# Cross-attention and routed experts on one core: expert tiles of the first three batches start before the last batch is routed

**Profiler page.** How to read it: one execution, slowest core, us unless ns; L and a number is a source line. 1 busy time by engine, 2 the same in 40 slices (tenths; PEclk the granted TensorE clock), 3 DMA queues, 4 the chain that set the end, 5 groups by cost and what they waited for, 6 DMA issues and landing times.

```text
span 151.9 us, 3521 instructions
## 1 busy us (share of the span) xinstructions
PE 136.2 (90%) x1203; PEld 112.5 (74%) x1203; DVE 89.9 (59%) x236; ACT 75.1 (49%) x185; POOL 65.4 (43%) x86
## 2 busy tenths in 40 slices
PE   5979868989999999999999899796959999999940
PEld 5958657758767877779666577485949999999940
DVE  0596985786658975789784675966711343433210
ACT  1545626667676466673647536201016555665700
POOL 7763003667863313333165333726400444554460
PEclk9999999999999999999999999999599999999995
DMA  4950000693945929669569450111143452000000
GB/s 125 234 151 0 5 1 0 221 289 120 325 103 195 306 74 310 165 165 286 144 195 289 99 184 0 37 39 69 69 121 115 136 137 85 9 25 29 19 0 0
DMA packets 20852, 18.52 MB, mean 122 GB/s; under 512 B 2915, under 2 KB 19088, under 8 KB 20836
## 3 DMA queue, kind: packets, MB, share of 16 engines
q1 hardware_dynamic: 18340, 15.94, 37.1%
q0 software_dynamic: 864, 1.58, 3.2%
q10 hardware_dynamic: 1632, 0.79, 2.1%
HBM read 8.10 MB, written 10.59 MB: 123 GB/s over the span
## 4 chain that ended last, share of the span: by engine, by line
PE 73%; DVE 9%; DMA 9%; issue 3%; ACT 2%; POOL 2%; SPq 0%; ACTq 0%; POOLq 0%
PE bank_pv L1080 9%; PE banks_s L1062 7%; PE banks_s L1232 5%; PE banks_s L1055 4%; PE bank_pv L1232 4%; PE bank_q L1248 4%; PE bank_misc L1248 4%; PE bank_misc L1093 4%; PE bank_pv L1084 4%; DMA wq_sb<-in_L_xattn_W_q_dram 3%; PE banks_s L1020 3%; PE banks_s L1024 3%; DVE maxima L708 2%; PE bank_misc L976 2%; PE bank_q L976 2%
## 5 line engine op out<-in xcount | busy, mean ns | idle before, releaser
L438 POOL TENSOR_TENSOR p_sum<-probs 128x512 f32<-128x512 f32 x16 | 20.7, 1291 | 41.8 <-ACT probs L563 35.9
L563 ACT ACTIVATE probs<-banks_s,mask_bias 128x512 f32<-128x512 f32 x32 | 21.3, 685 | 10.2 <-PE banks_s L1062 10.2
L708 DVE TENSOR_REDUCE maxima<-banks_s 128x4 f32<-128x1024 f32 x16 | 19.6, 1223 | 10.7 <-PE banks_s L1024 10.5
L1080 PE MATMUL bank_pv<-probs,v_sb 128*64 128x256 f32 x128 | 17.3, 392 | 0.0
L494 POOL DMA_INDIRECT out_dram<-a_place,probs x7 | 7.5, 1067 | 16.7 <-DVE a_place L936 16.7
L932 DVE COPY w_tile<-w_sb 128x516 f32 x15 | 6.4, 430 | 13.3 <-issue 7.9
L612 ACT ACTIVATE xsT<-banks_s 128x128 f32<-128x128 f32 x15 | 4.1, 277 | 20.0 <-PE banks_s L1222 20.0
L1080 PEld LDWEIGHTS bank_pv<-probs,v_sb 128*64 128x64 f32 x128 | 7.7, 136 | 4.5 <-ACT probs L563 0.4
L533 ACT ACTIVATE qk_hi<-bank_q 128x512 fp32r<-128x512 f32 x13 | 7.8, 598 | 5.3 <-PE bank_q L978 5.2
L702 DVE TENSOR_TENSOR qk_lo<-bank_q,qk_hi 128x512 fp32r<-128x512 f32 x13 | 8.9, 687 | 2.4 <-ACT qk_hi L533 2.1
L1055 PE MATMUL banks_s<-neg_rows,first_rows 64*128 64x512 f32 x32 | 8.0, 493 | 2.4 <-DVE maxima L708 1.4
(11 more groups left out here) (223 smaller groups left out, 339.4 us busy)
## 6 DMA issues: line engine op xcount, KB each, us to landing
routed<-pad SPq DMA_DIRECT2D x13, 642.5 KB, 6.8
w_sb<-in_L_ffn_W_dram SPq DMA_DIRECT2D x4, 768.0 KB, 6.9
rows<-routed SPq DMA_DIRECT2D x8, 128.5 KB, 2.1
w_sb<-in_L_ffn_W_dram SPq DMA_DIRECT2D x2, 512.0 KB, 5.5
probs<-routed SPq DMA_DIRECT2D x6, 128.5 KB, 2.2
x_sb<-in_x_dram SPq DMA_DIRECT2D x2, 256.0 KB, 4.7
ctx_sb<-in_ctx_dram ACTq DMA_DIRECT2D x2, 192.0 KB, 5.0
wq_sb<-in_L_xattn_W_q_dram ACTq DMA_DIRECT2D x1, 256.0 KB, 4.8
```

The source lines that it names most:

```text
L438: pool.tensor_tensor(p_sum[:, n % 2, :], probs[:, n % 2, 0, :], probs[:, n % 2, 1, :], ALU.add)\
L563: act.activation(probs[:, n % 2, jb, :].rearrange("p (k n) -> p k n", k=2), banks_s2[:, :, jb * S:(jb + 1) * S], ACT.Exp, bias=mask_bias[: ...
L708: dve.tensor_reduce(maxima[:, b, 2 * hp:2 * hp + 2, :].rearrange("p h n -> p (h n)"), banks_max(m)[:, :, :].rearrange("p k (n j) -> p (k n ...
L1080: pe.matmul(dst[DH * k:DH * (k + 1), 0:S], v_sb[:, b % 2, jb, h * DH:(h + 1) * DH], probs[:, n % 2, jb, k * S:(k + 1) * S], start=(jb == 0 ...
```

**Old kernel.**

| what | value |
|---|---|
| time, median of 3 (lowest to highest) | 153.97 us (153.73 to 154.14) |
| the profiled execution: its time, its span | 153.7 us, 151.9 us |
| TensorE busy | 136.2 us (90%) |
| VectorE, ScalarE, GpSimd busy | 89.9, 75.1, 65.4 us |
| chain that ended last | TensorE 73%, VectorE 9%, DMA 9% |
| scatter of a block to `routed` on GpSimd (L452) | x8, 1019 ns each |

**Reference program.**

```python
x = x + tanh(g_xattn) * attention(layernorm(x), ctx, mask)     # x (4, 256, 128), ctx (4, 256, 96), 8 heads of 64
n = layernorm(x)                                                # 1024 tokens of 128
indices = argmax(softmax(n @ Wr + br))                          # one of 8 experts
for i in range(8):
    xi = n * (indices == i)                                     # the other tokens are rows of zeros
    out += relu(xi @ W1[i] + b1[i]) @ W2[i] + b2[i]             # W1 128x512, W2 512x128
x = x + tanh(g_ffn) * out
```

**Patch.** The tiles are cut twice. After batch 2 is routed, six tiles (`FULL`) are cut from the counts of the first three batches, the full ones first and then those of the experts with most rows left; they are loaded and computed while the last batch is normalised, routed and scattered. What is left of each region, with the last batch behind it, is cut into 11 further tiles (`LATE`), so 17 tiles run instead of 15. The pieces of batch 2 (`ahead`) move to banks_s1 and to places between pairs 13 to 15; batch 1's pieces move with them. The two DMAs that bring a half batch's maxima into `neg_rows` are issued by ScalarE instead of SyncE. Results of the first six tiles go to `x_sb`, the others to `probs`; late tiles load into the place of `qk_hi`. The regions of `routed` are 128 rows longer. Not shown: new constants made by GpSimd, `place_first_tiles` (7 VectorE steps that turn `cut_n` into the rows of the six tiles), `experts_of` (3 steps, the former end of `cut`), `start_of_last` (3 steps), and `ahead_rank`, which ranks batch 2 as `rank` did and counts.

```diff
-    TILES = T // P + E - 1
-    ROWS = E * T + P
+    FULL = (B - 1) * S // P
+    LATE = max((T - full * P - (FULL - full) * -(-(((B - 1) * S) - full * P) // E) + E * (P - 1)) // P
+               for full in range(FULL + 1))
+    TILES = FULL + LATE
+    REGION = T + P
+    ROWS = E * REGION + P
...
+            if k == 0 and b == last:
+                uses += [("scores", ("values", b, 1)), ("maxima", ("max", b, 1)), ("maxima", ("xnT", b - 2))]
+            elif k == 0:
                 uses += [("scores", ("values", b, 1)), ("maxima", ("max", b, 1))] if here else []
             if k == 1:
-                uses += [("scores", ("xnT", b - 2)), ("maxima", ("logits", b - 2))] if b >= 2 else []
+                uses += [("scores", ("logits", b - 2))] if b == last else []
+                uses += [("scores", ("xnT", b - 2)), ("maxima", ("logits", b - 2))] if 2 <= b < last else []
             if k == 2:
-                uses += [("scores", ("project", b - 1) if done else ("x",))] if here else []
-                uses += [("maxima", ("rank", b - 2))] if b == last else []
-                uses += [("queries" if b < 0 else "maxima", ("max", b + 1, 0))] if ahead else []
+                uses += [("scores", ("project", b - 1) if done else ("x",))] if 0 <= b < last else []
+                uses += [("queries" if b < 0 else "maxima", ("max", b + 1, 0))] if more else []
+                uses += [("scores", ("rank", b - 2))] if b == last else []
             if k == 3:
                 rank_first = 2 <= b < last
                 uses += [("scores", ("rank", b - 2))] if rank_first else []
-                uses += [("attend" if rank_first else "scores", ("values", b + 1, 0))] if ahead else []
-                uses += [("scores", ("xnT", b - 1)), ("maxima", ("logits", b - 1))] if b == last else []
...
-                    half_n = 2 * b + half
-                    if half_n == 0:
-                        sp.wait_ge(s["rows_zeroed"], 1)
-                    if half_n >= MAX_SLOTS:
-                        sp.wait_ge(s["s2_ready"], 2 * (half_n - MAX_SLOTS + 1) * JB)
-                    for at in (0, DH):
-                        sp.dma_start(neg_rows[at:at + 1, half_n % MAX_SLOTS, :].bitcast(F32),
-                                     neg_max[:, half_n, :].bitcast(F32)).then_inc(row_set[half_n], 16)
...
-            start = tile_start(sp, 1)
+            start = tile_start(sp, 0)
+            sp.wait_ge(s["rows_sent"], 16 * last * IB)
+            load_tile(sp, 0, start)
+            for k in range(1, FULL):
+                load_tile(sp, k, tile_start(sp, k))
+            sp.wait_ge(s["tile_rows_ready"], 2)
+            start = tile_start(sp, FULL)
             sp.wait_ge(s["rows_sent"], 16 * NB)
-            load_tile(sp, 1, start)
-            for k in range(2, TILES):
+            load_tile(sp, FULL, start)
+            for k in range(FULL + 1, TILES):
...
+                if t == PAIRS - 2:
+                    norm(ahead)
+                    pool.wait_ge(s["xn_ready"], NB + (ahead + 1) * IB)
...
-                if k == 2 and b >= 1:
+                if k == 2 and 1 <= b < last:
                     norm(b - 1)
-                if k == 3 and b >= 2:
+                if k == 3 and 2 <= b < last:
                     send(b - 2)
-
+                if t == PAIRS - 2:
+                    send(ahead - 1)
+            send(ahead)
+            norm(last)
+            pool.wait_ge(s["xn_ready"], NB + (last + 1) * IB)
+            for k in range(FULL):
+                pool.wait_ge(tile_loaded[k], 16)
             for i in range(IB):
-                n = last * IB + i
-                pool.wait_ge(s["var_ready"], G + last + i + 1)
-                pool.tensor_tensor(rstd[:, n:n + 1], var_eps[:, n:n + 1], neg_half[:, 0:1], ALU.pow)\
-                    .then_inc(s["rstd_ready"], 1)
-                pool.wait_ge(s["rstd_ready"], G + last + i + 1)
-            send(last - 1)
-            for i in range(IB):
-                pool.wait_ge(s["slot_ready"], last + i + 1)
+                pool.wait_ge(s["slot_ready"], last + 1)
                 send_block(last * IB + i)
...
+                half_n = 2 * b + half
+                if half_n == 0:
+                    act.wait_ge(s["rows_zeroed"], 1)
+                if half_n >= MAX_SLOTS:
+                    act.wait_ge(s["s2_ready"], 2 * (half_n - MAX_SLOTS + 1) * JB)
+                emptied(act, "max", b, half)
+                for at in (0, DH):
+                    act.dma_start(neg_rows[at:at + 1, half_n % MAX_SLOTS, :].bitcast(F32),
+                                  neg_max[:, half_n, :].bitcast(F32)).then_inc(row_set[half_n], 16)
...
+            for a, z in ((0, FULL), (FULL, TILES)):
+                for k in range(a - 2, z):
+                    if k + 2 < z:
+                        keep_xs(k + 2)
+                    if k == -2:
+                        keep_last_xnT()
+                    if a <= k + 1 < z:
+                        relu(k + 1)
...
+            def cut_first_tiles():
+                dve.wait_ge(s["ahead_counts_made"], 1)
+                then_wait(dve.tensor_tensor(full[:, :, 0:FULL], counts[:, :, None].broadcast_to([P, E, FULL]),
+                                            steps_first[:, :, :], ALU.is_ge))
+                then_wait(dve.tensor_reduce(fulls[:, :], full[:, :, 0:FULL], AX.X, ALU.add))
+                then_wait(dve.scalar_tensor_tensor(out=key[:, :], in0=fulls[:, :], scalar=-float(P), in1=counts,
+                                                   op0=ALU.mult, op1=ALU.add))
+                then_wait(dve.tensor_tensor(longer[:, :, :], key[:, None, :].broadcast_to(square),
+                                            key[:, :, None].broadcast_to(square), ALU.is_gt))
+                then_wait(dve.tensor_tensor(longer_n[:, :, :], longer[:, :, :], fulls[:, None, :].broadcast_to(square),
+                                            ALU.add))
+                then_wait(dve.tensor_reduce(place_n[:, :], longer_n[:, :, :], AX.X, ALU.add))
+                then_wait(dve.scalar_tensor_tensor(out=cut_n[:, :], in0=place_n[:, :], scalar=float(FULL),
+                                                   in1=fulls[:, :], op0=ALU.is_lt, op1=ALU.add))
+                dve.scalar_tensor_tensor(out=base[:, :], in0=cut_n[:, :], scalar=float(P), in1=counts, op0=ALU.mult,
+                                         op1=ALU.max).then_inc(s["base_ready"], 1)
...
+            def cut():
+                dve.wait_ge(s["left_counts_made"], 1)
+                parts = [P, E, PARTS]
+                then_wait(dve.tensor_tensor(full[:, :, 0:PARTS], left_bank[:, 0:E, None].broadcast_to(parts),
+                                            steps_left[:, :, :], ALU.is_gt))
+                then_wait(dve.tensor_reduce(need[:, :], full[:, :, 0:PARTS], AX.X, ALU.add))
+                d_at = step(dve.scalar_tensor_tensor(out=delta[:, :], in0=need[:, :], scalar=-float(P), in1=gap[:, :],
+                                                     op0=ALU.mult, op1=ALU.add))
+                then_wait(dve.tensor_tensor(need_upto[:, :, :], need[:, None, :].broadcast_to(square), upto[:, :, :],
+                                            ALU.mult))
+                then_wait(dve.tensor_reduce(ends[:, :], need_upto[:, :, :], AX.X, ALU.add))
+                every = [P, LATE, E]
                 then_wait(dve.tensor_tensor(passed[:, :, :], ends[:, None, :].broadcast_to(every), tile_n[:, :, :],
                                             ALU.is_le))
+                dve.wait_ge(s["dve_step"], d_at)
+                passed_at = step(dve.tensor_tensor(passed_n[:, :, :], passed[:, :, :],
+                                                   delta[:, None, :].broadcast_to(every), ALU.mult))
                 e_at = step(dve.tensor_reduce(tile_e[:, :], passed[:, :, :], AX.X, ALU.add))
-                passed_at = step(dve.tensor_tensor(passed_n[:, :, :], passed[:, :, :],
-                                                   need[:, None, :].broadcast_to(every), ALU.mult))
-
+                dve.wait_ge(s["dve_step"], passed_at)
+                then_wait(dve.tensor_reduce(tile_0[:, :], passed_n[:, :, :], AX.X, ALU.add))
+                then_wait(dve.scalar_tensor_tensor(out=tile_q[:, :], in0=tile_0[:, :], scalar=first_row[:, 0:1],
+                                                   in1=tile_p[:, :], op0=ALU.add, op1=ALU.add))
+                dve.tensor_scalar(tile_row[:, FULL:TILES], tile_q[:, :], float(ROWS - P), None, ALU.min)\
+                   .then_inc(s["tile_rows_ready"], 1)
...
+                if t == PAIRS - 2:
+                    residual(ahead)
+                    place(ahead - 1)
+                    norm(ahead)
+                if t == PAIRS - 1:
+                    route(ahead)
...
-            place(last - 1)
+            place(ahead)
+            cut_first_tiles()
             normalise(PAIRS - 1)
+            place_first_tiles()
+            experts_of(0, FULL)
...
+            take_w1(0)
```

(194 more changed lines are left out.)

261 lines of the change are left out of this document (142 added, 119 removed).

**Effect.** Run time went up by 14.9%.

The changed kernel takes 179.88 us (median of 4, 175.66 to 184.78) against 153.91 us; the ratio is 1.1495, with a 95% interval of 1.1351 to 1.1639. The profiled execution took 175.66 us, with a span of 173.9 us against 151.9: 22.0 us more. The ratio is taken from the two faster executions alone (175.66 and 178.21 us, mean granted TensorE clock 0.972 and 0.958), as the other two were slow ones, at clocks of 0.922 and 0.915.

The account below looks back on a forecast made before the run. The prediction took a chain of waits, then TensorE's pace of 2.12 us a tile, as the bound. Losses of 4.2 + 1.8 + 2.6 + 1 + 1.7 less 6.4 gave 4.9 us, 4 taken: 158.0 us, range 154.5 to 161.0.

Parts of the forecast that it names:

- this price: Among the tiles: gaps of 2 us could lower the granted clock and add 2 us.
- the project piece: Moved between pairs 13 and 14 it fills a wait; an earlier scatter ahead of GpSimd's last p_sum gives that back: 0.
- Tile 0's matmuls: First tile's start: needing only batch 2's scatter, its matmuls start at about 107.5 us instead of 113.84, 6.4 us earlier.
- two scatters, their landing and the load: From batch 2's slots at 98.15 us, two issues of about 1 us each, landing and load bring tile 0 to about 106.5.
- Two more tiles: Tile phase, where TensorE sets the pace: two extra tiles lose 2 x 2.12 = 4.2 us.
- the wait for the ranks: Before down(0): the last batch's six VectorE routing steps precede the rank TensorE awaits, leaving it 1.8 us idle.
- the wait of tile 3's up matmuls for their W1: At up(3): VectorE's second cut stands ahead of take_w1(3), so up(3) waits about 2.6 us.
- The small pieces between tiles and the seam: Logits, rank and transposes between tiles: 1 us; warm-up matmuls, transposes and empty pipeline after tile 5: 1.7 us.
- The second scatter: During the first six tiles: the second scatter should be hidden behind tiles 2 to 5.

**Why the prediction missed, point by point.**

Forecast were 158.0 us (154.5 to 161.0) and slower; measured were 179.88 us. The direction was right, the size was not. The sum added 4 us to the kernel before; the profiled executions lie 22.0 us apart: 13.0 us from the new issuer of the maxima rows, 3.7 us in the rest of the attention and 5.2 us from the cuts and tiles. Without the first of these it would still have been 162.9 us, above the range.

**The main cause had no term.** In the change ScalarE issues the two DMAs that bring each half batch's score maxima to `neg_rows`, and no longer SyncE; the sum held nothing for this. With only that part put back, the changed kernel took 162.9 us and its last attend ended 13.0 us earlier (100.09 against 113.05 us); with only that part done, the kernel before took 166.6 us instead of 153.6 in the one of its four executions that had a like clock, and more in the others. The mechanism is what the rows meet on their way. Before, SyncE issued a half batch's rows (4 KB a DMA) first and then its own transfers of pads and weights (0.5 to 0.8 MB each). In the change both engines wait for the same event, and SyncE's large transfers start at that moment: in one half batch SyncE's weights were issued at 84.72 us and ScalarE's rows at 84.78. Six of the eight half batches' landings stand on the chain that ended last and took 4.30 to 6.05 us, where the one on the chain before took 3.01. With SyncE's transfers held back until the rows had landed, and ScalarE still issuing, 12.0 of the 13 us came back. That leaves 0.9 us for the rival, that ScalarE loses its time by issuing, less than the 2.0 us by which the last attend's end differed between executions of unchanged code. The Trainium skill's page "DMA: Bandwidth & Descriptors", section "Issuing engines are not separate DMA queues", says that DMAs of all engines run on the same 16 DMA engines and interleave, so that issuing from several engines saves only the time of issuing; the trace agrees in that the rows landed in 5.73 us with the DMA engines 97% busy.

TensorE stood idle 10.6 us for rows in the changed kernel and 1.5 us with SyncE's issue, so the waits are 9.1 of the 13 us. They have a price besides: after the one that ended at 91 us TensorE's granted clock had a mean of 0.72 for 6 us, and an attend's eight matmuls took 1.98 us instead of 1.08; after the longest, of 3.20 us, it was 0.50 from 55 to 58 us. With SyncE's issue it was 1.00 from 20 us to the last attend. The forecast had named this price, 2 us for pauses of 2 us, but among the tiles, where the changed kernel's clock was 1.00 from 122 to 142 us.

**The rest of the attention was put at 0:** the project piece was to gain what the earlier scatter on GpSimd costs. It lost 3.7 us (the last attend ended at 100.09 us with SyncE's issue, at 96.40 in the kernel before). The scatters ahead of the last p_sum made the last attend wait 1.64 us; moved behind it, the wait was gone and the attend ended at 98.65 us. Another 1.50 us was a wait for rows landing in 5.03 us. The longer regions need 15 pad transfers instead of 13, so that three pads stood ahead of the weights in the half batch before and not one; from 73 to 76 us, when these rows were issued, the DMA engines were 98% busy against 38% in the kernel before. That fits the pads as the reason, but leaving them out was not tried.

**Tile 0's matmuls were to start 6.4 us earlier.** Counted from the last attend's end, they start 7.57 us earlier (9.87 us behind it instead of 17.44). The size was near, the path was not, and that is luck. The forecast went by two scatters, their landing and the load. In the changed kernel the load waited for VectorE's first cut instead, which had no term there: batch 2's slots were ready at 114.20 us, the rows of the first tiles at 118.57 us, 4.4 us later, and SyncE did not wait for the scatters after that. The load took 2.03 us and not the 2.77 taken from the profile before.

**The tiles were to lose 11.3 us.** They lost 12.77 us. Two more tiles cost 4.13 us (forecast 4.2), shown by leaving them out; the wait for the ranks 1.57 us (1.8); the wait of tile 3's up matmuls for their W1 2.01 us (2.6), read from the trace. The small pieces between tiles and the seam, put at 2.7 us, are what is left, 5.06 us, and were the term sized worst. Most of that is the seam after tile 5: from that tile's down matmuls to the next tile's it is 5.60 us (141.14 to 146.74 us) where TensorE's pace is 2.12 us a tile, so 3.5 us more against a forecast of 1.7. Net, tiles and cuts cost 5.2 us, against a sum of 4.9 of which I had taken 4. The second scatter was hidden, as said.

**How much can be had back.** Little was, and the clock is why in both trials. Copying tile 3's W1 ahead of the second cut gave 0.45 us where 2 were expected, since TensorE, at a clock of 0.50 for 2 us, reached tile 3 too late to have waited that long. Scattering batch 1 behind the last p_sum started the first tile 1.4 us earlier, and this was lost again before the first result, since TensorE ran at half clock after the pause for the routing. How much of the 5 us a better order would bring back stays open.

**What to carry to other kernels.**

Ask of each small DMA on a critical chain which large transfers are issued at the same event, and by whom: the small one has to be issued ahead of them on their queue, as before (landing in 3.01 us), or they have to be held until it has landed (12.0 of 13 us came back), and moving it to a less busy engine can undo an order that nothing in the code states. A change with many parts needs a term in the sum for each part, above all for one that looks like bookkeeping. Work pulled ahead into a pause is worth its length less what the extra pieces, waits and a lower clock take behind it.

**What the runs showed of the hardware that I had not expected.**

A VectorE instruction of 128x16 elements, `ranked`, took 1.99 us (timeline of the changed kernel with SyncE's issue: 97.45 to 99.44 us); the same step for the last batch took 0.17 us. It ended with GpSimd's p_sum (98.11 to 99.39 us). The Trainium skill's page "SBUF — State Buffer", section "SBUF: two separate sides", says that a VectorE instruction with two SBUF inputs and a GpSimd instruction that reads SBUF exclude each other for a whole instruction, and that whichever starts first gets the ports. The trace agrees on the block; by its start times VectorE's instruction came first and still ended last.

TensorE's clock fell to 0.50 behind pauses that the change had opened, and not in each execution that had them. With batch 1's scatters moved behind the last p_sum it was 0.50 from 114 us on, behind a window with 0.78 us of matmuls in 2 us, and the first result came 1.5 us later after its first up matmul than with SyncE's issue alone (8.42 us against 6.91), where the clock fell only about when the first result began (0.63 from 117 to 118 us). With pads and weights held until the rows had landed it was 0.50 for 6 us right after the last attend and again ahead of the first result, and the stretch from the last attend to the last result took 2.9 us longer (58.27 us against 55.41). Two executions in which the wait for rows near 80 us was 1.94 and 2.12 us had 0.50 from 82 to 84 us, and their attention ended 2.0 us later than with a wait of 1.50 us and a clock of 1.00 there; at most 0.6 us of that is the wait itself. In another execution the wait was 1.92 us and the clock stayed at 1.00, so the length of the wait alone does not tell which it will be.
